# An attention and quantized feed-forward block: weight codes stored as 2-byte words of every fourth row, and VectorE's reciprocals, products and causal masks moved in its order

## The chip, the cores and the metric

The kernel runs on all 8 cores of one Trainium2 chip, each core on one of 8 batch elements of 2048 x 1024. A time is that of the slowest core, in microseconds of the device. The engines are TensorE (PE, matmuls; PEld its weight loads), VectorE (DVE), ScalarE (ACT), GpSimd (POOL) and SyncE (SP); here the last two mostly issue DMAs, and ScalarE issues a few.

## What is computed

```python
xn = layernorm(x)                              # x: 2048 x 1024 on each core
# attention: 16 heads of 64, causal, with a linear position bias per head
scores = q @ k.T / 8 + slope[h] * (kpos - qpos)      # -inf where kpos > qpos
attn = softmax(scores) @ v @ w_out + b_out
# feed-forward, on xn, with weights rounded to {-1, 0, 1} / scale(w) and
# activations rounded to 8 bits per row:
gate = silu(bitlinear(xn, w_gate)); up = bitlinear(xn, w_up)      # 1024 -> 4096
y = x + attn + bitlinear(gate * up, w_down)                       # 4096 -> 1024
```

The scale of a weight matrix is one over the mean of its absolute values, so each of the three matrices (4 M values, 16 MB) is read twice: once for the mean, once to be turned into codes.

## The kernel before

Everything is written by hand for five instruction streams that meet at semaphores; each engine's queue is in order. There are four stages.

*Layer norm and V.* For each of 16 tiles of 128 rows VectorE computes statistics and a row's scale (`dve_stats`, `dve_amax`, `dve_rstd`), ScalarE normalizes and quantizes, VectorE subtracts the rounding constant (two instructions a tile, one for each half of an interleaved order), transposes the pairs of bf16 as 4-byte words in 32 x 32 blocks and SyncE stores the result in `s_n`. TensorE transposes the normalized rows and computes V; the first Q and K are projected here too.

*Attention.* Heads go in eight pairs in the order of `SEQ`, queries in two halves: 16 groups. A step is one block of 128 keys against 512 queries, for both heads of the pair. For each step TensorE makes scores, ScalarE exponentials, VectorE zeroes the causal triangle where there is one (`dve_mask`), and three steps later TensorE multiplies by V (`pe_pv`). Between these come projections of Q and K for the next pair, in half groups, into one bank that VectorE must empty (`dve_qk`) before the next may begin. The sums of the exponentials stand in row 65 of an output. At the end of a group GpSimd spreads them over partitions (`nsum`), VectorE takes the reciprocals (`nrec`), GpSimd stores them and loads them back broadcast over 64 partitions (`nbc`, into one buffer, which needs the products before to be done), and VectorE multiplies (`nmul`).

In the same stage the feed-forward weights pass by in chunks of 128 rows, six buffers ahead. ScalarE adds up absolute values (`act_abs`, the unneeded values go to a scrap tile), and when a matrix's mean is known VectorE turns chunk by chunk into 1-byte codes (`dve_code`): clip, scale to fp8, and a 32 x 32 transpose of 4-byte words; SyncE stores each chunk in scratch memory (`sp_codes`) and later loads a whole matrix transposed (`sp_wT`), in runs of 128 bytes. Two of the three matrices are coded here; w_down is coded between the `dve_up` of tiles 4 to 11 of the feed-forward stage.

All this stands in one list, `ORDER`, written by `attn_order`; each engine walks through it and does its own events. A planner keeps a time `now` of its own, the sum of modelled step times, and puts norm events in when they are due and weight units in as the modelled time allows. The lines for the norm events of group i are

```python
first = max(now, norm[-1][0] - 12.0 if norm else 0.0)
norm += [(first + 10.0, ("nrec", i)), (first + 10.0, ("nbc", i)),
         (first + 22.0, ("nmul", i, 0)), (first + 23.0, ("nmul", i, 1))]
```

VectorE does the mask of a step at the step's `score` event.

*Output projection*, 16 tiles. *Feed-forward*: for each of 16 tiles TensorE runs 64 matmuls for gate and 64 for up (L605) into a ring of six banks; ScalarE applies silu, VectorE multiplies (`dve_up`, L954) and quantizes the row (`dve_quant`), GpSimd stores the result in `s_n2`. Twelve tiles later (`LAG`) SyncE loads it transposed into one of two tiles `n2T`, TensorE runs 64 down matmuls (L623), and VectorE adds the residuals (`dve_y`), which SyncE has loaded into `acc` and `xr`. The matmul of half a down tile waits for VectorE's sums of the tile before.

## Time and profile before

| | |
|---|---|
| median of 3 runs | 1378.48 us (1378.34 to 1379.33) |
| profiled execution | 1381.99 us, span 1380.4 us on core 4 |
| span of the 8 cores | 1361.2 to 1380.4 us |
| busy on core 4 | PE 1210.6 us (88%), DVE 793.8 (58%), ACT 529.6 (38%), POOL 120.5 (9%) |
| DMA packets | 349001, of which 290144 under 512 bytes |

The span runs from the first to the last instruction of the slowest core; the device's time holds some 1.6 us more. A busy share is a mean over stages that differ, so the stages are looked at one by one. Attention lasts on core 4 from 137 to 588 us, the output projection to 657, the feed-forward stage to the end. Idle time is told with what ended it; where several were awaited, with the last.

### The profile page before, as it was taken

The numbers are of one execution on the slowest core, as the hardware profiler recorded it, in microseconds if no ns is written. First come the engines' busy times: TensorE is split into PE (matmuls) and PEld (weight loads), VectorE is DVE, ScalarE is ACT, GpSimd is POOL, SyncE is SP. The second block draws the span as 40 slices with busy tenths as digits, with TensorE's granted clock in tenths as the row PEclk, the third lists the DMA queues.
The fourth block names the chain that finished last, engine by engine and source line by source line (L and its number), as shares of the span: only waits on it lengthen the run. The fifth ranks groups of instructions, "written<-read, shape, count | busy, mean of one in ns | idle before, by whom it ended". The sixth has DMA issues, their size and how long they took to land.

```text
span 1380.4 us, 19536 instructions; the slowest of 8 cores (1361.2 to 1380.4 us)
## 1 busy us (share of the span) xinstructions
PE 1210.6 (88%) x5265; PEld 485.4 (35%) x5304; DVE 793.8 (58%) x1423; ACT 529.6 (38%) x957; POOL 120.5 (9%) x171
## 2 busy tenths in 40 slices
PE   2879787777878887799999999999998999999996
PEld 1333232222322222233444344444443444344342
DVE  6884443675676888321266588888874534511121
ACT  3665798658676666611455211122110011000000
POOL 3211010121111011000000000000000000000000
PEclk9999898989988987799999999999999999999998
DMA  9467895867786678979666437476449134487783
GB/s 184 118 171 159 214 231 148 230 174 200 222 210 216 187 198 187 137 158 207 250 190 188 141 119 174 133 178 120 133 96 196 45 91 107 107 183 170 168 196 77
DMA packets 349001, 228.22 MB, mean 165 GB/s; under 512 B 290144, under 2 KB 304864, under 8 KB 348896
## 3 DMA queue, kind: packets, MB, share of 16 engines
q1 hardware_dynamic: 315696, 176.35, 52.1%
q0 software_dynamic: 30896, 42.23, 13.7%
q10 hardware_dynamic: 2304, 8.39, 1.8%
q8 instruction: 49, 0.80, 0.3%
q14 instruction: 56, 0.46, 0.1%
HBM read 184.72 MB, written 50.46 MB: 170 GB/s over the span
## 4 chain that ended last, share of the span: by engine, by line
PE 62%; DVE 13%; DMA 9%; issue 8%; ACT 5%; SPq 2%; DVEq 1%; POOL 0%; ACTq 0%; POOLq 0%
PE pb L605 30%; PE pb L623 15%; PE pb L681 5%; DMA ar<-s_rec 4%; PE pb L584 4%; ACT ar L805 3%; PE pb L713 3%; PE pb L697 3%; DMA s_rec<-ar 2%; DVE ar L1030 2%; DVE ar L1032 1%; DMA ar<-s_n 1%; PE pb L552 1%; SPq L483 1%; DVE ar L912 1%
## 5 line engine op out<-in xcount | busy, mean ns | idle before, releaser
L605 PE MATMUL pb<-ar 128*128 128x512 fp8e4 x2048 | 462.9, 387 | 0.9 <-DVE ar L876 0.9
L805 ACT ACTIVATE ar<-pb,ar 128x512 bf16<-128x512 f32 (+3 forms) x522 | 264.5, 606 | 128.7 <-PE pb L697 127.9
L605 PEld LDWEIGHTS pb<-ar 128*128 128x128 bf16 x2048 | 196.4, 96 | 265.9 <-issue 1.6
L623 PE MATMUL pb<-ar 128*128 128x512 fp8e4 x1024 | 233.5, 388 | 12.5 <-DMA ar<-s_n 9.6
L780 ACT ACTIVATE ar<-pb,ar 128x512 f32<-128x512 f32 x128 | 88.0, 688 | 377.4 <-PE pb L605 375.5
L681 PE MATMUL pb<-ar 128*128 128x512 bf16 x487 | 140.0, 415 | 45.0 <-DVE ar L1057 20.1
L954 DVE SCALAR_TENSOR_TENSOR ar<-pb,ar 128x512 f32<-128x512 f32 x128 | 94.2, 741 | 129.9 <-PE pb L605 129.2
L713 PE MATMUL pb<-ar 128*65 128x512 bf16 (+3 forms) x502 | 145.1, 374 | 26.0 <-DVE ar L1048 19.1
L623 PEld LDWEIGHTS pb<-ar 128*128 128x128 bf16 x1024 | 98.3, 96 | 147.2 <-issue 17.8
L697 PE MATMUL pb<-ar 64*128 64x512 bf16 (+3 forms) x502 | 118.4, 371 | 21.4 <-ACT ar L805 16.7
L792 ACT ACTIVATE ar<-ar 128x1024 bf16<-128x1024 f32 x96 | 103.2, 1075 | 1.9 <-DMA ar<-w_down 1.9
L1000 DVE SCALAR_TENSOR_TENSOR ar<-pb,ar 128x512 f32<-128x512 f32 x32 | 23.7, 750 | 123.2 <-PE pb L623 122.3
L713 PEld LDWEIGHTS pb<-ar 128*65 128x65 bf16 x502 | 51.6, 119 | 92.1 <-issue 67.7
L681 PEld LDWEIGHTS pb<-ar 128*128 128x128 bf16 x512 | 43.4, 102 | 104.9 <-issue 75.2
L1032 DVE TENSOR_SCALAR ar<-ar 128x1024 fp8e4<-128x1024 f32 x96 | 72.5, 755 | 10.3
L697 PEld LDWEIGHTS pb<-ar 64*128 64x128 bf16 x502 | 33.1, 94 | 128.7 <-issue 124.5
L1030 DVE TENSOR_SCALAR ar<-ar 128x1024 f32<-128x1024 f32 x96 | 77.3, 805 | 0.7
L1048 DVE TENSOR_TENSOR ar<-ar 128x128 bf16<-128x128 bf16 x256 | 47.0, 216 | 51.6 <-ACT ar L805 48.9
L1106 POOL DMA_DIRECT2D s_n<-ar x32 | 24.2, 757 | 548.8 <-DVE ar L987 548.8
L964 DVE TENSOR_REDUCE ar<-ar 128x1 f32<-128x4096 f32 x16 | 70.4, 4398 | 0.7
L904 DVE TENSOR_TENSOR ar<-ar 64x1024 bf16<-64x1024 f32 x32 | 38.9, 1216 | 45.8 <-DMA ar<-s_rec 45.2
L552 PE MATMUL pb<-ar 128*128 128x512 bf16 x248 | 64.3, 403 | 0.5 <-issue 0.2
(85 smaller groups left out, 765.8 us busy)
## 6 DMA issues: line engine op xcount, KB each, us to landing
ar<-w_gate SPq DMA_DIRECT2D x64, 512.0 KB, 5.4
ar<-w_up SPq DMA_DIRECT2D x64, 512.0 KB, 5.2
ar<-w_down SPq DMA_DIRECT2D x64, 512.0 KB, 5.9
ar<-x SPq DMA_DIRECT2D x32, 512.0 KB, 5.1
s_n<-ar POOLq DMA_DIRECT2D x32, 512.0 KB, 6.0
ar<-s_n SPq DMA_DIRECT2D x64, 256.0 KB, 7.5
ar<-s_rec POOLq DMA_DIRECT2D x32, 256.0 KB, 6.9
s_acc<-ar ACTq DMA_DIRECT2D x16, 512.0 KB, 7.6
```

The source lines that it names most:

```text
L552: e.matmul(self.P[k % 4][:], self.xnfm[:, 2048 * c + 128 * t:2048 * c + 128 * t + 128], self.wv[:, 1024 * c + 512 * half:1024 * c + 512 * ...
L605: ins = e.matmul(self.P[g % 6][:], nT[t % 4][:, c // 4, c % 4 // 2, c % 2], codes[:, c // 4, c % 4, 512 * oc:512 * oc + 512], start=(c == ...
L623: ins = e.matmul(self.P[6 + half][:], n2T[s % 2][:, c // 4, c % 4 // 2, c % 2], md[:, c // 4, c % 4, 512 * half:512 * half + 512], start=( ...
L681: ins = e.matmul(self.P[proj_bank(hp, qk)][:], self.wqk[hp % 2][:, 1024 * qk + 128 * c:1024 * qk + 128 * c + 128], self.xnfm[:, 2048 * c + ...
L697: e.matmul(self.P[at["bank"]][0:128, 0:z - a], self.k_fm[hp % 2][64 * loc:64 * loc + 64, 128 * ki:128 * ki + 128], self.q_fm[hp % 2][64 * ...
L713: e.matmul(self.P[HBANK[self.chain[(hp, loc, j)] % 3]][0:65, a:z], self.v_sb[:, 1040 * ki + 65 * h:1040 * ki + 65 * h + 65], self.p_sb[loc ...
L780: e.activation(out=self.h2[t % 2][:, 512 * oc:512 * oc + 512], in_=self.P[(16 * t + oc) % 6][:], func=AF.Silu, scale=self.dqg[:, t:t + 1]) ...
L792: e.activation(out=self.junk, in_=self.wqb[n % NB], func=AF.Abs, accum_out=self.accs[:, r:r + 1]).then_inc(self.act["act_abs"], 1)
L805: ins = e.activation(out=self.p_sb[loc][at["ring"]][:, q0 - 512 * j:q1 - 512 * j], in_=self.P[at["bank"]][0:128, q0 - st["wlo"]:q1 - st["w ...
L954: e.scalar_tensor_tensor(out=hs[:, 512 * oc:512 * oc + 512], in0=self.P[(16 * t + 8 + oc) % 6][:], scalar=self.dqu[:, t:t + 1], in1=hs[:, ...
L1030: own.inc(e.tensor_scalar(out=chunk, in0=chunk, scalar1=self.mav[w], scalar2=self.nmv[w], op0=ALU.min, op1=ALU.max))
L1032: own.inc(e.tensor_scalar(out=self.cq.bitcast(F8), in0=chunk, scalar1=self.wsv[w], scalar2=None, op0=ALU.mult, saturate=False))
```

## The change

Codes: chunk (t, m) of a weight matrix is now rows 512 t + 4 p + m, p from 0 to 127. VectorE transposes pairs of codes as 2-byte words and writes them 8 bytes apart, so that four chunks fill one tile with four neighbouring rows side by side. There are two such tiles of 2048 words; a store takes place every fourth chunk, and loads go in runs of 256 bytes. The fitting order of `n` and `n2` is a plain one, so that the two subtractions become one, and TensorE reads codes 2 bytes apart rather than 4. The sums of absolute values write back to the chunk. `bv_row` moves into the tiles of the codes, which are not in use yet.

Order: masks get events of their own, one step behind the scores and behind that step's weight units. Reciprocals and their broadcast are due at 6 planner units after the group rather than 10, products at 26 rather than 22. The first broadcast also waits for the stores of `s_n`.

n2T: six tiles instead of two, the four new ones in the space of the gate codes once these are used; from tile 6 on they are loaded three tiles ahead, behind the residuals.

```diff
@@ attn_order
                         order.append(("score", s, qh, loc) + key)
+                        scored.append(("mask", s, qh, loc) + key)
...
+                while scored[0][4:] != key:
+                    order.append(scored.pop(0))
                 if si >= 3:
                     pv(s, qh, keys[si - 3])
+            order += scored
+            scored = []
...
-                first = max(now, norm[-1][0] - 12.0 if norm else 0.0)
-                norm += [(first + 10.0, ("nrec", i)), (first + 10.0, ("nbc", i)),
-                         (first + 22.0, ("nmul", i, 0)), (first + 23.0, ("nmul", i, 1))]
+                first = max(now, norm[-1][0] - 16.0 if norm else 0.0)
+                norm += [(now + 6.0, ("nrec", i)), (now + 6.0, ("nbc", i)),
+                         (first + 26.0, ("nmul", i, 0)), (first + 27.0, ("nmul", i, 1))]
+                norm.sort(key=lambda entry: entry[0])
@@ layout
-        self.wsrc = [self.w_gate.rearrange("(t p) f -> t p f", p=128),
+        self.wsrc = [self.w_gate.rearrange("(t p m) f -> t m p f", p=128, m=4),
...
-        self.wqm = [b(WS + 512 * i, 512) for i in range(4)]
-        self.junk = b(WS + 2048, 1024)
+        self.wqm = [b(WS + 2048 * i, 2048) for i in range(2)]
...
-        self.n2T = [b(OU + 4096 * i, 4096) for i in range(2)]
+        self.n2T = [b(OU + 4096 * i, 4096) for i in range(2)] + [b(X + 4096 * i, 4096) for i in range(4)]
@@ sync
             if s >= 0:
-                e.wait_ge(self.d["d_n2s0"], 16 * (s + 1))
-                e.wait_ge(self.d["d_n2s1"], 16 * (s + 1))
-                if s >= 2:
-                    e.wait_ge(self.pe["pe_down"], 2 * (s - 1))
...
+                if s < 6:
+                    self.sp_n2T(e, s)
...
                 e.dma_start(out=self.xr[par], in_=xv[s]).then_inc(self.d["d_res%d" % par], 16)
+                if s == 5:
+                    for ahead in (6, 7, 8):
+                        self.sp_n2T(e, ahead)
+                elif s > 5 and s + 3 < NT:
+                    self.sp_n2T(e, s + 3)
@@ sp_codes
-        for done in range(self.stored, upto):
-            w, c = divmod(done, 32)
-            e.wait_ge(self.dve["dve_code"], done + 1)
-            e.dma_start(out=self.wdst[w][c],
-                        in_=self.wqm[done % 4].bitcast(I32)).then_inc(self.d["d_code%d" % (done % 4)], 16)
+        for g in range(self.stored // 4, upto // 4):
+            w, c = divmod(g, 8)
+            e.wait_ge(self.dve["dve_code"], 4 * g + 4)
+            e.dma_start(out=self.wdst[w][c], in_=self.wqm[g % 2]).then_inc(self.d["d_code%d" % (g % 2)], 16)
@@ new functions
+def n2T_at(s):
+    return s % 2 if s < 6 else (s - 4) % 6
...
+    def sp_n2T(self, e, s):
+        at = n2T_at(s)
+        e.wait_ge(self.d["d_n2s0"], 16 * (s + 1))
+        e.wait_ge(self.d["d_n2s1"], 16 * (s + 1))
+        if 2 <= s < 6:
+            e.wait_ge(self.pe["pe_down"], 2 * (s - 1))
+        elif 6 <= s < 10:
+            e.wait_ge(self.pe["pe_gate"], 8 * NT)
+        elif s >= 10:
+            e.wait_ge(self.pe["pe_down"], 2 * (s - 5))
...
@@ act_abs
-        e.activation(out=self.junk, in_=self.wqb[n % NB], func=AF.Abs,
+        e.activation(out=self.wqb[n % NB], in_=self.wqb[n % NB], func=AF.Abs,
@@ dve_code
-        if done >= 4:
-            e.wait_ge(self.d["d_code%d" % (done % 4)], 16 * (done // 4))
-        e.transpose(out=self.wqm[done % 4].bitcast(I32), in_=self.cq.bitcast(I32)).then_inc(self.dve["dve_code"], 1)
+        g, m = divmod(done, 4)
+        if g >= 2:
+            e.wait_ge(self.d["d_code%d" % (g % 2)], 16 * (g // 2))
+        e.transpose(out=self.wqm[g % 2].rearrange("p (j k m) -> p m j k", k=32, m=4)[:, m],
+                    in_=self.cq.rearrange("p (j k) -> p j k", k=32)).then_inc(self.dve["dve_code"], 1)
@@ dve_quant (and alike in layer norm)
-            for h in range(2):
-                own.inc(e.tensor_scalar(out=self.nq2.rearrange("t (c h p l) -> t h c p l", c=4, h=2, l=2)[:, h],
-                                        in0=hs[:, 2048 * hf:2048 * hf + 2048].rearrange("t (c p h l) -> t h c p l", c=4, h=2, l=2)[:, h],
-                                        scalar1=MAGIC, scalar2=None, op0=ALU.subtract))
+            own.inc(e.tensor_scalar(out=self.nq2, in0=hs[:, 2048 * hf:2048 * hf + 2048], scalar1=MAGIC, scalar2=None,
+                                    op0=ALU.subtract))
@@ gp_nbc
         if i > 0:
             e.wait_ge(self.dve["dve_norm"], 2 * i)
+        else:
+            for half in range(2):
+                e.wait_ge(self.d["d_n%d" % half], 16 * 8)
```

## Rows read from the trace of the kernel before

**Rows 1.** The chain that ended last: start us, us, what; merged pieces.
```profile
257.86 5.89 DMA s_rec<-ar
265.09 9.86 DMA ar<-s_rec
...
789.37 217.92 PE pb L605 x968
```

**Rows 2.** Core 4 by stretch of attention: engines' busy us, granted clock, DMA.
```profile
137.00:223.00 86.00, 63.47 (x276) 24.18 (x280) 34.96 (x92) 74.28 (x165) 11.34 (x19) 0.89 0.89 219
223.00:440.00 217.00, 167.87 (x712) 61.04 (x726) 145.69 (x312) 154.22 (x304) 31.59 (x46) 0.90 0.73 199
440.00:572.00 132.00, 102.19 (x395) 33.28 (x401) 101.33 (x209) 78.44 (x149) 14.08 (x20) 0.81 0.81 183
```

**Rows 3.** Waits of PE in attention, 137 to 588: total us, times, longest.
```profile
PE pb L681 <- DVE ar L1057: 20.1, 14, 3.6
PE pb L713 <- DVE ar L1048: 19.1, 11, 8.0
...
PE pb L681 <- DVE ar L1060: 15.3, 9, 8.1
```

**Rows 4.** Waits of DVE: two rows of 137:588, then one of 789:1033.
```profile
DVE ar L1048 <- ACT ar L805: 48.9, 68, 3.4
DVE ar L904 <- DMA ar<-s_rec: 45.2, 10, 9.4
...
DVE ar L954 <- PE pb L605: 11.8, 9, 3.5
```

**Rows 5.** DVE in order of time: start, us, instruction, idle before and releaser.
```profile
257.04 0.25 DVE L898 RECIPROCAL ar<-ar 128x16 f32<-128x16 f32 x1
...
275.11 2.47 DVE L904 TENSOR_TENSOR ar<-ar 64x1024 bf16<-64x1024 f32 x2 [5.01 <-DMA ar<-s_rec]
...
1013.14 0.45 DVE L1037 STREAM_TRANSPOSE ar<-ar 128x256 int32<-128x256 int32 x1 [6.95 <-DMA s_md<-ar]
```

**Rows 6.** PE in order of time, behind three pauses.
```profile
281.44 1.48 PE L681 MATMUL pb<-ar 128*128 128x512 bf16 x3 [8.07 <-DVE ar L1060]
...
1043.15 16.31 PE L623 MATMUL pb<-ar 128*128 128x512 fp8e4 x64 [6.87 <-DMA ar<-s_n]
...
1310.09 28.96 PE L623 MATMUL pb<-ar 128*128 128x512 fp8e4 x128 [1.94 <-DMA ar<-s_n]
```

**Rows 7.** Groups by line and shape, whole span: busy us, mean ns, idle before.
```profile
L1037 DVE STREAM_TRANSPOSE ar<-ar 128x256 int32<-128x256 int32 x96 | 42.7, 445 | 23.2 <-DVE ar L1032 15.8 <-DMA s_md<-ar 7.0
L981 DVE TENSOR_SCALAR ar<-ar 128x1024 bf16<-128x1024 f32 x64 | 41.5, 690 | 4.5 <-DVE ar L973 2.8
L987 DVE STREAM_TRANSPOSE ar<-ar 128x1024 int32<-128x1024 int32 x32 | 39.9, 1245 | 5.4 <-DVE ar L981 5.2
...
L740 ACT CAST ar<-pb 128x512 bf16<-128x512 f32 x32 | 17.4, 594 | 4.7 <-PE pb L555 4.7
L833 DVE TENSOR_SCALAR ar<-ar 128x512 bf16<-128x512 f32 x32 | 12.2, 423 | 0.2
L765 ACT COPY ar<-pb 128x512 f32<-128x512 f32 x16 | 9.4, 586 | 59.2 <-PE pb L587 59.2
L898 DVE RECIPROCAL ar<-ar 128x16 f32<-128x16 f32 x16 | 3.9, 242 | 0.0
L818 DVE MEMSET ar<- 128x256 bf16 x1 | 0.3, 272 | 0.9 <-issue 0.9
```

**Rows 8.** SP's DMA issues in order of time: start, us of issuing, count.
```profile
1018.91 7.83 SPq L472 DMA_DIRECT2D ar<-s_md  x4
1026.88 11.93 SPq L483 DMA_DIRECT2D ar<-s_n  x4
...
1206.40 8.52 SPq L483 DMA_DIRECT2D ar<-s_n  x4
1215.02 3.40 SPq L492 DMA_DIRECT2D ar<-s_acc  x1
```

More of the change, by code:

```diff
@@ L130, in attn_order @@
              for s in range(8) for qh in range(2)}
-    projs, now = 0, 0.0
+    projs, now, scored = 0, 0.0, []
     def proj(s):
@@ L476, in sync @@
                 par = s % 2
-                e.wait_ge(self.d["d_n2s0"], 16 * (s + 1))
-                e.wait_ge(self.d["d_n2s1"], 16 * (s + 1))
-                if s >= 2:
-                    e.wait_ge(self.pe["pe_down"], 2 * (s - 1))
-                n2v = self.s_n2.rearrange("(t b i) (w q k) -> t q i w b k", b=4, i=32, q=4, k=32)
-                for q in range(4):
-                    e.dma_start(out=self.n2T[par].bitcast(I32)[32 * q:32 * q + 32, :].rearrange("i (w b k) -> i w b k", b=4, k=32),
-                                in_=n2v[s, q]).then_inc(self.d["d_n2T%d" % par], 16)
+                if s < 6:
+                    self.sp_n2T(e, s)
                 if s < 2:
@@ L507, in sp_codes @@
     def sp_codes(self, e, upto):
[L509 to L514 removed]
+        for g in range(self.stored // 4, upto // 4):
+            w, c = divmod(g, 8)
+            e.wait_ge(self.dve["dve_code"], 4 * g + 4)
+            e.dma_start(out=self.wdst[w][c], in_=self.wqm[g % 2]).then_inc(self.d["d_code%d" % (g % 2)], 16)
+        self.stored = max(self.stored, upto // 4 * 4)
     def sp_codes_stored(self, e, n):
         self.sp_codes(e, n)
[L518 to L519 removed]
+        for i in range(2):
+            e.wait_ge(self.d["d_code%d" % i], 2 * n)
+    def sp_n2T(self, e, s):
[8 more added lines that the diff above has]
+            e.wait_ge(self.pe["pe_down"], 2 * (s - 5))
+        n2v = self.s_n2.rearrange("(t b i) (w q k) -> t q i w b k", b=4, i=32, q=4, k=32)
+        for q in range(4):
+            e.dma_start(out=self.n2T[at].bitcast(I32)[32 * q:32 * q + 32, :].rearrange("i (w b k) -> i w b k", b=4, k=32),
+                        in_=n2v[s, q]).then_inc(self.d["d_n2T%d" % at], 16)
     def sp_nT(self, e, t):
@@ L529, in sp_wT @@
     def sp_wT(self, e, codes, stored, q, sem):
-        e.dma_start(out=codes.bitcast(I32)[32 * q:32 * q + 32, :].rearrange("i (c g k) -> i c g k", c=2, k=32),
-                    in_=stored.rearrange("(g i) (c q k) -> q i c g k", i=32, q=4, k=32)[q]).then_inc(self.d[sem], 16)
+        e.dma_start(out=codes[32 * q:32 * q + 32, :].rearrange("i (c g r) -> i c g r", c=4, r=128),
+                    in_=stored.rearrange("(g i) (c q r) -> q i c g r", i=32, q=4, r=128)[q]).then_inc(self.d[sem], 16)
     def tensor(self, e):
@@ L588, in tensor @@
                          start=False, stop=True).then_inc(self.pe["pe_out"], 1)
-        mg = self.mg.bitcast(F8).rearrange("p (c t o) -> p c o t", c=2, o=4)
-        mu = self.mu.bitcast(F8).rearrange("p (c t o) -> p c o t", c=2, o=4)
-        md = self.md.bitcast(F8).rearrange("p (c t o) -> p c o t", c=8, o=4)
-        nT = [tile.rearrange("p (c h t l) -> p c h l t", c=2, h=2, l=2) for tile in self.nT]
-        n2T = [tile.rearrange("p (c h t l) -> p c h l t", c=8, h=2, l=2) for tile in self.n2T]
+        mg = self.mg.bitcast(F8).rearrange("p (c t o) -> p c o t", c=4, o=2)
+        mu = self.mu.bitcast(F8).rearrange("p (c t o) -> p c o t", c=4, o=2)
+        md = self.md.bitcast(F8).rearrange("p (c t o) -> p c o t", c=16, o=2)
+        nT = [tile.rearrange("p (c t o) -> p c o t", c=4, o=2) for tile in self.nT]
+        n2T = [tile.rearrange("p (c t o) -> p c o t", c=16, o=2) for tile in self.n2T]
         for t in range(NT + LAG):
@@ L604, in tensor @@
                         for c in range(ND):
-                            ins = e.matmul(self.P[g % 6][:], nT[t % 4][:, c // 4, c % 4 // 2, c % 2],
-                                           codes[:, c // 4, c % 4, 512 * oc:512 * oc + 512],
+                            ins = e.matmul(self.P[g % 6][:], nT[t % 4][:, c // 2, c % 2],
+                                           codes[:, c // 2, c % 2, 512 * oc:512 * oc + 512],
                                            start=(c == 0), stop=(c == ND - 1))
@@ L617, in tensor @@
                     e.wait_ge(self.dve["dve_wsv"], 3)
-                e.wait_ge(self.d["d_n2T%d" % (s % 2)], 64 * (s // 2 + 1))
+                e.wait_ge(self.d["d_n2T%d" % n2T_at(s)], 64 * sum(n2T_at(i) == n2T_at(s) for i in range(s + 1)))
                 for half in range(2):
@@ L622, in tensor @@
                     for c in range(NO):
-                        ins = e.matmul(self.P[6 + half][:], n2T[s % 2][:, c // 4, c % 4 // 2, c % 2],
-                                       md[:, c // 4, c % 4, 512 * half:512 * half + 512],
+                        ins = e.matmul(self.P[6 + half][:], n2T[n2T_at(s)][:, c // 2, c % 2],
+                                       md[:, c // 2, c % 2, 512 * half:512 * half + 512],
                                        start=(c == 0), stop=(c == NO - 1))
@@ L831, in vector @@
                     e.wait_ge(self.dve["dve_nb"], t)
[L832 to L835 removed]
+                own.inc(e.tensor_scalar(out=self.nq, in0=self.xt[t % 4], scalar1=MAGIC, scalar2=None, op0=ALU.subtract))
                 own.settled(e)
@@ L849, in vector @@
         for ev in ORDER:
-            if ev[0] == "score":
+            if ev[0] == "mask":
                 self.dve_mask(e, ev[1:])
```

37 lines of the change are left out of this document (15 added, 22 removed).

## The prediction

> **What bounds the kernel now.** I read the stages first, then who waits for whom in the worst stage, then the order of time around the longest waits, and last the price of single instructions.
>
> The stages of core 4, the slowest, show where TensorE is not full. In the feed-forward stage it runs matmuls of 512 columns back to back, 968 in 217.92 us, or 225 ns each [rows 1]; at 2.4 GHz 512 columns are 213 ns, so little can be had there. Attention, 137 to 588 us, is different [rows 2]. From 137 to 223 ScalarE is busy 74.28 of 86 us: it bounds that stretch. From 223 to 440 and from 440 to 572 no engine is full, and TensorE's granted clock means 0.90 and 0.81: its upper level (2.4 GHz) with spells at the lower (1.2 GHz) behind pauses. From 440 on VectorE has 101.33 of 132 us to do, the most of any engine but TensorE.
>
> The table of waits says why. Three rows put 20.1, 19.1 and 15.3 us of TensorE's idle time in attention, 54.5 together, down to VectorE: the evacuations of the Q and K projections (L1057, L1060) and the causal masks (L1048) come late [rows 3]. VectorE itself stands still 48.9 us in 68 waits for ScalarE's exponentials, and 45.2 us in 10 waits for the DMA that brings the reciprocals (L904) [rows 4]. As its queue is in order, each such wait holds the evacuations and masks behind it. One place shows the whole chain: the reciprocals are made at 257.04 [rows 5], the store takes 5.89 us and the broadcast load 9.86 [rows 1], the product that waited 5.01 us ends near 277.6 [rows 5], and TensorE, whose next projection wants its bank back, restarts at 281.44 after 8.07 us idle [rows 6].
>
> **The parts, and what each is worth.**
>
> *Reciprocals sooner, products later.* From 257.04 to 275.0 the path takes 18 us. The planner leaves 12 of its units between reciprocal and product; evaluating its own arithmetic, attention is 352 units and lasts 451 us, so a unit is 1.28 us and 12 are 15.4 us: too few. The new due times are 6 and 26, so 20 units, 25.6 us, or 23.8 if attention shrinks to some 418 us. That covers 18 us, and the 45.2 us should go. Two things could take some back. A load of one product's reciprocals waits for the product before; the new rule keeps products 10 units apart or more, and with the planner's times they come out at least 13 apart, 17 us against the 9.86 of the load. And the reciprocal at 6 units, 7.7 us, may now come before its sums; its own path is evacuation, GpSimd's issue, and a small DMA, for which the comparable store took 5.89. I allow half a microsecond for each of 15: 8 us back.
>
> *Masks a step later.* A mask now stands behind the next step's exponentials rather than its own, with the code work between. What remains is the flush at the end of each of the 16 groups, and the ScalarE-bound stretch, where VectorE's wait is no loss. I take half: 24 of the 48.9 us. Behind a late mask stands the second matmul of attention, three steps on; its margin falls from three steps to two.
>
> *Codes in 2-byte words.* The 4-byte transposes cost 445 ns for 256 elements and 1245 for 1024 [rows 7]: 1.042 ns an element and 178 ns fixed. The new one moves 512 elements and writes each 2 bytes 8 bytes from the last. At the same pace it takes 178 + 533 = 712 ns, 0.267 more. No row shows a 2-byte transpose. From below, two elements at a time would be 445 ns, nothing added. From above, the nearest row of a strided 2-byte write is the memset of every 65th element, 272 ns for 256 [rows 7], no slower than 1.06 ns an element; so stepping costs nothing there, but a memset reads nothing, and I keep two and three slots for an element (1.245 and 1.78 us) for the rivals. I take 712 ns: 64 codes in attention add 17 us to VectorE. In the feed-forward tiles 4 to 11 four codes a tile add 1.07 us; VectorE waits 11.8 us there for TensorE [rows 4], over eight tiles 1.4 each, so it fits.
>
> A rule of the Trainium skill speaks against this part. Its page "Vector Engine (DVE) Microarchitecture Reference", section 5.2, says that a port streams at full rate only over runs of at least two adjacent 4-byte words, and lists 1.71 ns a column for a destination that hops at every element and 2.50 for one stepping 24 words. By that, an estimate, the transpose takes 1.05 to 1.46 us. The memset row does not bear the rule out, but it is another instruction.
>
> *What attention gains.* VectorE is relieved of 45.2 + 24 - 8 - 17 = 44 us out of 94.1 us of waits. TensorE's 54.5 us of idle time came from those waits; in proportion 0.47 x 54.5 = 26 us go. The clock lost 217 x 0.10 + 132 x 0.19 = 47 us of full-speed time [rows 2]; much of that lay in pauses, so I let 7 us come back. Attention: -33 us. Bounds: -15 if most stalls only change their name, and -70 if all 54.5 and a third of the clock return.
>
> *Fewer, longer DMAs of codes.* Stores go from 96 to 24, and the loads back go in runs of 256 bytes, half as many. That meets one place on the path: before the first down tile VectorE stood 6.95 us for a free code buffer [rows 5], SyncE needed 7.83 us to issue the last loads of w_down codes and 11.93 for the first n2T tile [rows 8], and TensorE restarted at 1043.15 after 6.87 us [rows 6]. With two buffers of four chunks the wait for a buffer is gone, but the last store is four times as large; half the packets make the 7.83 about 4. From SyncE's 1018.91 to 1043.0 are 24.1 us for 16,384 runs; 12,288 make 18, starting a microsecond or two sooner: landed near 1036, when TensorE arrives. I take -6 (0 to -7).
>
> *Six n2T tiles.* In the tail TensorE waited 1.94 us at 1310.09 for a tile [rows 6], and a bit more elsewhere: at most -3. But after tile 5 SyncE issues three tiles in a row, 8.52 us each, and then the residual loads, 3.40 and more [rows 8]. The loads for tile 6 then go out about 25 us late, near 1231, and the sum they feed near 1238, with TensorE ready at 1235: a new pause of 3 to 4 us, made good once. Net +1 (-3 to +6).
>
> *Merged subtractions.* Two of 512 at 423 ns become one of 1024 at 690 [rows 7]: at most 156 ns for each of 16 tiles, less because the two overlap: -1 us in layer norm, which VectorE paces. In the feed-forward stage it is off the path.
>
> *At nothing:* absolute values written in place as f32: copies of one shape take 594 ns into bf16 and 586 into f32 [rows 7]. Weight rows 16 KB apart: loaded six chunks ahead. The denser moving operand: 225 against 213 ns leaves 12 ns x 3072 = 37 us at the most, but nothing in the row ties that to stride, so I take 0.
>
> Sum: -33 - 6 + 1 - 1 = -39. The profiled execution took 1382.0 us (span 1380.4): 1343. The runs' median is 1378.48, 0.25% lower: **1339.5 us**.
>
> **Rivals.**
>
> *Two slots for a written element* (1.245 us, 0.8 more). Then 32 codes add 26 us to each code stretch. In 223 to 440 VectorE has room (145.69 of 217) and some 12 us of gain stay; in 440 to 572 101.33 + 26 leave none. The feed-forward tiles overrun by (3.2 - 1.4) x 8 = 14 us, of which five free banks of 1.8 us absorb 9, and the pause before the first down tile stays: +5. Result about 1371. Against it: the memset row. For it speaks the rule of the Trainium skill named above, on the page "Vector Engine (DVE) Microarchitecture Reference".
>
> *On the other side: three slots or more* (1.78 us, 1.33 more). 440 to 572 holds 144 us of VectorE work, some 15 more than now; the other stretch keeps -5; the feed-forward overrun is 31 - 9 = 22. Together about +30: 1409. It decides from about 1.45 us a transpose on.
>
> *VectorE stays the brake although its waits go*: masks with two steps' margin behind 2.5 us codes, and 110 us of work in the 132 us stretch. Then only the early stretch gains, -18 in attention: 1355.
>
> *More comes back*: all 54.5 us and a third of the clock, -70 in attention: 1303.
>
> *The waits move, not go*: reciprocals stand 3 us for their sums, 15 x 3 = 45 us, as much as was taken away. Then some 5 us are left: 1374. Against it: VectorE's idle time before the reciprocals is 0.0 now [rows 7].
>
> **How the numbers follow.** Forecast 0.49 (its own range 1322 to 1352), two slots 0.17, three or more 0.08, VectorE the brake 0.11, more back 0.11, waits moved 0.04. A measurement of this kernel tells about 0.2%, 2.8 us, from no change. Faster: all of the forecast, the brake and the larger gain, most of two slots and of the moved waits, 0.86; same 0.05; slower 0.09. The range 1312 to 1372 leaves out three slots, the far end of two slots, and more than half of the larger gain: about 0.2.
>
> **What would show it.** The transpose's row: 712 ns, or 1.0 us and up. The wait of L904's successor for s_rec: under 8 us, or still tens. Masks' wait for exponentials: about half. The three TensorE rows: under 30 us together, and the clock of the two later stretches above 0.9. Before the first down tile: no pause over 2 us. In the tail: one pause near 3 us at tile 7. The prediction is wrong if attention still takes 440 us or more, above all by the transpose's price, or if the new prefetch holds the residual loads again and again.

## The result: 2.7% slower, and where the time went

The changed kernel takes 1417.7 us (1416.6 and 1418.9), against 1378.9 for the kernel before beside it: a ratio of 1.0273 (95% interval 1.0228 to 1.0318). Executions in which the cores of a die ran at a lower clock are left out, here and in the table of experiments. The profiled execution took 1418.9 us, its span 1417.3 us on core 6. The forecast was 1339.5, and the range to 1372 did not hold it.

Stage by stage, as a mean over the eight cores (each core's first feed-forward matmul, first down matmul, end of the last gate or up matmul, and end of span, from its own row of time):

| us | before | after | difference |
|---|---|---|---|
| start to first feed-forward matmul (layer norm, attention, output projection) | 649.0 | 681.7 | +32.7 |
| from there to the first down matmul | 384.4 | 384.2 | -0.2 |
| from there to the last gate or up matmul | 131.5 | 126.5 | -5.0 |
| from there to the end | 207.0 | 210.7 | +3.7 |
| sum | 1372.0 | 1403.1 | +31.1 |

On such a mean two executions differ by some 4 us: up to the tail (the work behind the last gate or up matmul) the third experiment is this same kernel, and its first row reads 686.0.

The same stretches as in [rows 2], now of core 6 (busy us of PE, PEld, DVE, ACT, POOL with counts, then the granted clock of TensorE, the DMA share and GB/s):

```profile
137.00:223.00 86.00, 67.66 (x294) 24.77 (x292) 35.34 (x98) 74.62 (x166) 12.24 (x19) 0.88 0.89 228
223.00:440.00 217.00, 174.85 (x716) 60.07 (x714) 161.33 (x298) 151.46 (x300) 32.64 (x46) 0.90 0.72 193
440.00:572.00 132.00, 89.73 (x349) 29.26 (x348) 115.45 (x196) 66.38 (x127) 10.92 (x17) 0.82 0.60 164
```

VectorE's work grows by 15.6 us in the second and 14.1 in the third stretch, and in the third TensorE does 12 us less. On this core the clock is what it was; as a mean over the eight cores, 137 to 580 us, it is 0.86 against 0.89. The waits of the two engines in attention, 137 to 615 us (total us, times, longest), answer to [rows 3] and the first part of [rows 4]:

```profile
PE pb L738 <- DVE ar L1070: 47.8, 29, 8.7
DVE ar L1079 <- PE pb L706: 41.4, 15, 10.2
DVE ar L1082 <- PE pb L706: 34.9, 19, 5.9
DVE ar L1070 <- ACT ar L830: 17.7, 25, 3.9
PE pb L706 <- DVE ar L1079: 16.1, 11, 5.2
DVE ar L920 <- DMA ar<-ar: 9.7, 5, 4.4
PE pb L706 <- DVE ar L1082: 6.8, 8, 1.8
DVE ar L926 <- DMA ar<-s_rec: 4.6, 1, 4.6
```

Before, VectorE waited 27.6 us for TensorE's projections (core 4, 137 to 588 us):

```profile
DVE ar L1060 <- PE pb L681: 14.9, 12, 3.9
DVE ar L1057 <- PE pb L681: 12.7, 9, 3.0
```

The wait for the broadcast reciprocals is all but gone, 45.2 to 4.6, and that of the masks for exponentials fell from 48.9 to 17.7, more than the half that was forecast. But TensorE's wait for masks (L738, was L713) rose from 19.1 to 47.8, and VectorE now waits 76.3 us for the projections (L1079 and L1082). The groups by shape say what fills VectorE (busy us, mean ns), beside [rows 7]:

```profile
L1058 DVE STREAM_TRANSPOSE ar<-ar 128x512 bf16<-128x512 bf16 x96 | 126.7, 1320 | 17.2 <-DVE ar L1052 16.4
L817 ACT ACTIVATE ar<-ar 128x1024 f32<-128x1024 f32 x96 | 102.9, 1072 | 0.0
L1002 DVE TENSOR_SCALAR ar<-ar 128x2048 bf16<-128x2048 f32 x32 | 39.3, 1227 | 4.5 <-DVE ar L995 2.8
```

The transpose takes 1320 ns, not the 712 of the forecast; 445 was the price before. In the feed-forward stage two things meet. First a row of the chain (start, us), then of the waits TensorE's longest for VectorE, 789 to 1073 us:

```profile
684.88 110.68 PE pb L630 x512
```

```profile
PE pb L630 <- DVE ar L976: 11.1, 18, 1.0
```

A matmul takes 110.68 / 512 = 216 ns, where [rows 1] has 225; and TensorE stands 18 times for VectorE, which it did not do before: the four codes of a tile now overrun the time that VectorE has (experiment e2 takes that price away). The gain and the loss cancel: 384.2 against 384.4 us.

Then the pauses that answer to [rows 6], and SyncE's issues beside [rows 8] (start, us of issuing, count):

```profile
1072.23 16.01 PE L648 MATMUL pb<-ar 128*128 128x512 fp8e4 x64 [6.64 <-DMA ar<-s_n]
1271.90 44.48 PE L648 MATMUL pb<-ar 128*128 128x512 fp8e4 x192 [12.90 <-DVE ar L1020]
1361.79 43.29 PE L648 MATMUL pb<-ar 128*128 128x512 fp8e4 x192 [2.27 <-DVE ar L1020]
```

```profile
1050.59 3.60 SPq L484 DMA_DIRECT2D ar<-s_md  x4
1054.34 12.50 SPq L543 DMA_DIRECT2D ar<-s_n  x4
...
1226.07 32.44 SPq L543 DMA_DIRECT2D ar<-s_n  x12
1258.61 2.18 SPq L497 DMA_DIRECT2D ar<-s_acc  x1
```

The last loads of w_down codes are issued in 3.60 us instead of 7.83, but TensorE still stands before the first down tile, 6.64 us here, and 4.8 in the mean of the cores against 5.1 before. Three n2T tiles in a row keep SyncE for 32.44 us, the residual loads follow at 1258.61, and TensorE stands 12.90 us for the sum they feed. VectorE's wait for residuals in the tail, of after (1200 to 1417 us) and then of before (1180 to 1380):

```profile
DVE ar L1014 <- DMA ar<-x: 100.3, 8, 23.4
```

```profile
DVE ar L994 <- DMA ar<-x: 26.1, 9, 6.1
```

### The profile page after: what moved, and what is told of

Same layout as the page of the kernel before. It is cut to its first block, busy times and chain, and to the rows that moved or that the text cites. A ratio compares the mean times of both kernels' runs of the same rounds, so it can differ in the third digit from the quotient of the medians.

```text
span 1417.3 us, 19369 instructions; the slowest of 8 cores (1393.5 to 1417.3 us)
## 1 busy us (share of the span) xinstructions
PE 1211.5 (85%) x5304; PEld 491.4 (35%) x5304; DVE 857.5 (61%) x1375; ACT 529.0 (37%) x957; POOL 119.6 (8%) x171
## 4 chain that ended last, share of the span: by engine, by line
PE 44%; DVE 24%; issue 12%; SPq 10%; ACT 4%; DMA 4%; DVEq 1%; POOL 0%; ACTq 0%; POOLq 0%
PE pb L630 15%; SPq L543 8%; PE pb L648 7%; PE pb L706 6%; PE pb L738 5%; PE pb L609 4%; PE pb L722 4%; DVE ar L1052 3%; DVE ar L1050 3%; DVE ar L986 2%; ACT ar L830 2%; DVE ar L976 2%; DMA ar<-x 2%; PE pb L577 2%; SPq L497 1%
## 5 line engine op out<-in xcount | busy, mean ns | idle before, releaser
L630 PE MATMUL pb<-ar 128*128 128x512 fp8e4 x2048 | 449.6, 381 | 12.2 <-DVE ar L976 11.1
L630 PEld LDWEIGHTS pb<-ar 128*128 128x128 bf16 x2048 | 199.3, 98 | 260.9 <-issue 27.0
L648 PE MATMUL pb<-ar 128*128 128x512 fp8e4 x1024 | 230.9, 389 | 26.2 <-DVE ar L1020 19.5
L738 PE MATMUL pb<-ar 128*65 128x512 bf16 (+3 forms) x502 | 151.4, 378 | 59.1 <-DVE ar L1070 47.8
L706 PE MATMUL pb<-ar 128*128 128x512 bf16 x512 | 147.8, 420 | 23.2 <-DVE ar L1079 16.1
L976 DVE SCALAR_TENSOR_TENSOR ar<-pb,ar 128x512 f32<-128x512 f32 x128 | 91.1, 734 | 113.9 <-PE pb L630 113.9
L648 PEld LDWEIGHTS pb<-ar 128*128 128x128 bf16 x1024 | 101.6, 100 | 155.0 <-issue 40.5
L1058 DVE STREAM_TRANSPOSE ar<-ar 128x512 bf16<-128x512 bf16 x96 | 126.7, 1320 | 17.2 <-DVE ar L1052 16.4
L722 PE MATMUL pb<-ar 64*128 64x512 bf16 (+3 forms) x502 | 118.9, 379 | 18.6 <-ACT ar L830 16.0
L817 ACT ACTIVATE ar<-ar 128x1024 f32<-128x1024 f32 x96 | 102.9, 1072 | 0.0
L738 PEld LDWEIGHTS pb<-ar 128*65 128x65 bf16 x502 | 51.7, 118 | 133.1 <-issue 107.5
L1014 DVE TENSOR_TENSOR ar<-ar 128x1024 f32<-128x1024 f32 x16 | 19.6, 1225 | 101.7 <-DMA ar<-x 100.3
L706 PEld LDWEIGHTS pb<-ar 128*128 128x128 bf16 x512 | 43.4, 102 | 90.2 <-issue 60.0
L577 PE MATMUL pb<-ar 128*128 128x512 bf16 x256 | 66.1, 405 | 0.0
L609 PE MATMUL pb<-ar 128*128 128x512 bf16 x256 | 60.8, 380 | 0.1
```

Of the source, the lines that this page charges most:

```text
L609: e.matmul(self.P[2 + k % 4][:], self.afm[c][:, 128 * t:128 * t + 128], self.wo[:, 1024 * c + 512 * half:1024 * c + 512 * half + 512], sta ...
L630: ins = e.matmul(self.P[g % 6][:], nT[t % 4][:, c // 2, c % 2], codes[:, c // 2, c % 2, 512 * oc:512 * oc + 512], start=(c == 0), stop=(c ...
L648: ins = e.matmul(self.P[6 + half][:], n2T[n2T_at(s)][:, c // 2, c % 2], md[:, c // 2, c % 2, 512 * half:512 * half + 512], start=(c == 0), ...
L706: ins = e.matmul(self.P[proj_bank(hp, qk)][:], self.wqk[hp % 2][:, 1024 * qk + 128 * c:1024 * qk + 128 * c + 128], self.xnfm[:, 2048 * c + ...
L722: e.matmul(self.P[at["bank"]][0:128, 0:z - a], self.k_fm[hp % 2][64 * loc:64 * loc + 64, 128 * ki:128 * ki + 128], self.q_fm[hp % 2][64 * ...
L738: e.matmul(self.P[HBANK[self.chain[(hp, loc, j)] % 3]][0:65, a:z], self.v_sb[:, 1040 * ki + 65 * h:1040 * ki + 65 * h + 65], self.p_sb[loc ...
```

## The experiments

This was the theory after the result: the transpose's write, 8 bytes from element to element, is the price, and the three loads in a row cost some 10 us more; against them stands a gain of TensorE's denser operand (codes 2 bytes apart rather than 4). Its rivals were that the order itself loses, or that a 2-byte transpose is dear in any form. Ratios are to the kernel before, run on the same chip, with 95% intervals.

| run | median us | ratio | to first feed-forward matmul, mean of cores |
|---|---|---|---|
| e1 order alone, on before | 1376.8 | 0.9999 (0.9979 to 1.0018) | 645.2 |
| e2 changed, transpose writes side by side | 1382.8 | 1.0029 (1.0003 to 1.0055) | 664.3 |
| e3 changed, old tail | 1404.7 | 1.0200 (1.0153 to 1.0246) | 686.0 |
| e4 denser operand alone, on before | 1359.7 | 0.9856 (0.9818 to 0.9895) | 648.4 |
| e5 earlier reciprocals with later products, on before | 1369.6 | 0.9935 (0.9907 to 0.9963) | 637.5 |
| e6 masks alone, on before | 1373.2 | 0.9965 (0.9942 to 0.9987) | 646.8 |
| e7 products alone, on before | 1365.7 | 0.9903 (0.9867 to 0.9938) | 636.4 |
| e8 changed, pairs by a 4-byte transpose, old tail | 1351.7 | 0.9796 (0.9736 to 0.9856) | 650.9 |
| e9 as e8, of the order only the products | 1339.9 | 0.9753 (0.9687 to 0.9819) | 636.7 |
| e10 as e9, with later masks | 1345.0 | 0.9739 (0.9691 to 0.9786) | 638.0 |
| e11 as e9, products later still | 1347.8 | 0.9783 (0.9757 to 0.9808) | 645.4 |
| e12 as e9, n2T one tile ahead behind the residuals | 1338.9 | 0.9723 (0.9688 to 0.9758) | 636.6 |
| e13 masks and products, on before | 1367.0 | 0.9900 (0.9856 to 0.9943) | 638.4 |
| e14 whole order, reciprocals at 8, on before | 1374.2 | 0.9954 (0.9927 to 0.9981) | 645.1 |
| e15 changed, transpose steps 4 bytes | 1382.0 (one) | | 662.2 |

**e1, order alone.** The hunks of `attn_order`, of the `mask` event and of `gp_nbc`, and nothing else, on the kernel before.

> The kernel before with only the order in attention changed: reciprocals due sooner, products later, masks a step later; codes, transposes, tiles and tail as before. Theory (the loss comes from the transpose, 1320 ns against 445, 96 times): without it the order gives what the prediction wanted of it, attention of 451 us falls by 25 to 45 us, 1335 to 1355 us in all, and VectorE's wait for the broadcast reciprocals is under 8 us. Rival (the later masks are themselves the loss: in the changed kernel TensorE waits 47.8 us for them, 19.1 before): 1375 us or more, with TensorE's wait for masks above 40 us here too.

It gives nothing: the gain of the theory does not come. The time lies in the rival's range, but the rival's sign does not come either: TensorE's wait for masks is 31.5 us, not above 40. Its waits, 137 to 590 us (core 2):

```profile
DVE ar L1066 <- PE pb L687: 38.3, 21, 4.4
PE pb L719 <- DVE ar L1054: 31.5, 23, 4.7
DVE ar L1063 <- PE pb L687: 31.5, 16, 3.5
DVE ar L1054 <- ACT ar L811: 19.2, 30, 3.7
DVE ar L904 <- DMA ar<-ar: 19.1, 7, 7.1
PE pb L687 <- DVE ar L1063: 16.2, 9, 6.6
DVE ar L910 <- DMA ar<-s_rec: 4.4, 1, 4.4
```

As a mean over the eight cores, 137 to 580 us, VectorE's waits for ScalarE and DMAs fall from 89.0 to 42.8 us, its waits for TensorE rise from 43.8 to 91.1, and TensorE's waits for VectorE go from 71.3 to 66.8 only. VectorE got 46 us, and spent them waiting for matmuls; TensorE's stalls for late evacuations fell, those for late masks rose.

**e2, dense write, and e15, step of 4 bytes.** The written view of the transpose:

```diff
-  self.wqm[g % 2].rearrange("p (j k m) -> p m j k", k=32, m=4)[:, m]
+  self.wqm[g % 2].rearrange("p (m j k) -> p m j k", k=32, m=4)[:, m]                        # e2
+  self.wqm[g % 2].rearrange("p (h j k m) -> p h m j k", h=2, k=32, m=2)[:, m // 2, m % 2]   # e15
```

> The changed kernel with one edit: the 2-byte transpose writes its 512 elements side by side in its quarter of the tile instead of 8 bytes apart, so the rows of codes stand in another order and the feed-forward result is another one; the work is the same in kind and amount. Theory (the step of 8 bytes between written elements is the price): the transpose falls from 1320 ns to some 700, attention comes back by 25 us or more, 1365 to 1385 us in all. Rival (a 2-byte transpose costs 2.2 ns an element however it writes): 1250 ns or more and within 5 us of 1418.9.

> The changed kernel with the 2-byte transpose writing every second 2-byte word (4 bytes apart) instead of every fourth (8 bytes apart); the codes stand in another order, so the feed-forward result is another one. Steps of 2 and 8 bytes took 711 and 1320 ns. Theory (any hop between written elements costs the same): 1300 ns or more. Rival (the price grows with the step): 800 to 1100 ns.

The transpose's own row in e2, and then in e15 (ns: least, median, most; first and last start in us):

```profile
L1058 DVE STREAM_TRANSPOSE ar<-ar x96: 711/711/712, 226.9 to 1015.3; 128x512 bf16<-128x512 bf16 x96
```

```profile
L1058 DVE STREAM_TRANSPOSE ar<-ar x96: 747/754/764, 224.5 to 1013.1; 128x512 bf16<-128x512 bf16 x96
```

So 2-byte elements are not dear as such; the step is: 711, 754 and 1320 ns for 2, 4 and 8 bytes. Neither expectation for 4 bytes held: it is nearly free. The dense write brings back 17.4 us before the feed-forward stage (681.7 to 664.3; the theory wanted 25 or more) and 16.2 in it (384.2 to 368.0 up to the first down matmul). That takes the changed kernel back to the time of the kernel before (1.0029), not below it: e1 is at 645.2, 19.1 us earlier than e2. e2 also has the very price that the prediction took for the transpose, and still lies 43 us above its forecast.

**e3, the old tail.** Two n2T tiles, each loaded before its residuals, as before.

```diff
-    return s % 2 if s < 6 else (s - 4) % 6
+    return s % 2
-                if s == 5:
-                    for ahead in (6, 7, 8):
-                        self.sp_n2T(e, ahead)
-                elif s > 5 and s + 3 < NT:
-                    self.sp_n2T(e, s + 3)
```

> The changed kernel with the two n2T tiles and the order of loads of the kernel before; all else as changed. Theory (three tiles loaded in a row, 32.4 us of issuing, hold the residual loads up, and VectorE then waits for residuals up to 23.4 us): the tail from the last gate to the end falls from 201.6 us to 186 to 190, about 1405 us in all. Rival (the tail is longer for the late VectorE work before it): the tail stays above 197 us, within 4 us of 1418.9.

It takes 1404.7 us, as the theory said, and the pause of 12.90 us is away; what is left of TensorE's pauses behind the last gate:

```profile
1222.43 55.41 PE L638 MATMUL pb<-ar 128*128 128x512 fp8e4 x256 [3.15 <-DVE ar L1010]
1279.57 110.67 PE L638 MATMUL pb<-ar 128*128 128x512 fp8e4 x512 [1.73 <-DMA ar<-s_n]
```

Its tail takes 200.7 us in the mean, against 210.7 in the changed kernel.

**e4, the denser operand.**

```diff
-  mg = self.mg.bitcast(F8).rearrange("p (c t o) -> p c o t", c=2, o=4)
+  mg = self.mg.bitcast(F8).rearrange("p (c t o) -> p c o t", c=4, o=2)     # mu alike, md with c=16
```

> The kernel before with one edit: TensorE reads the codes of the three weight matrices 2 bytes apart instead of 4, which takes them in another order, so the feed-forward result is another one; count, shape and order of the matmuls are the same. Theory (the denser moving operand is what took a matmul of 512 columns from 225.1 to 215.8 ns): 9.3 ns x 3072 = 28 us less at most, some of it given back where VectorE bounds: 1350 to 1362 us. Rival (the matmul is faster for what goes on beside it, not for its operand): 225 ns and 1376 to 1381 us.

The first feed-forward matmuls of before, then of e4:

```profile
657.66 118.02 PE L605 MATMUL pb<-ar 128*128 128x512 fp8e4 x520 [0.94 <-DVE ar L876]
```

```profile
654.14 112.39 PE L605 MATMUL pb<-ar 128*128 128x512 fp8e4 x520 [0.94 <-DVE ar L876]
```

The same 520 recorded matmuls take 5.63 us less, at the same place. The theory holds: the whole kernel gains 17 to 20 us, and the three rows from the first feed-forward matmul on give 24.6 of the 28 (370.4, 126.6 and 201.3 us). TensorE's pauses for n2T tiles took some back, 9.0 us against 7.9 in the mean of the cores; where the rest went was not tried.

**e5, e6, e7: the order in parts.** e5 has the `norm` lines (reciprocals and products) and `gp_nbc` of the change, e6 the masks, e7 only the products:

```diff
-                first = max(now, norm[-1][0] - 12.0 if norm else 0.0)
+                first = max(now, norm[-1][0] - 16.0 if norm else 0.0)
-                         (first + 22.0, ("nmul", i, 0)), (first + 23.0, ("nmul", i, 1))]
+                         (first + 26.0, ("nmul", i, 0)), (first + 27.0, ("nmul", i, 1))]
```

> The kernel before with only reciprocals and products moved; the masks stay at their own step. With the masks moved as well this gained nothing (1.000), although VectorE's 45.2 us of waiting for the broadcast reciprocals were gone. Theory (the later masks eat what the reciprocals give: TensorE waited 31.5 us for them, 19.1 before): alone it comes out at 1355 to 1368 us, with VectorE's wait for the broadcast under 8 us. Rival (the reciprocals now stand for their sums, 19.1 us, and what is gone before one instruction of VectorE comes back before another): 1373 to 1381 us.

> The kernel before with only the masks a step later. Theory (they eat what the reciprocals give): 1384 to 1396 us, TensorE's wait for masks above 30 us. Rival (the masks' place is as good as free in time, for what VectorE no longer waits for exponentials it does codes and evacuations): 1372 to 1381 us.

> The kernel before with the products alone due 4 planner units later (26 and 27 instead of 22 and 23); reciprocals stay at 10, masks as before. The broadcast is awaited by 4 units less, some 5 us, of waits that were 4.5 us in the mean. Theory (VectorE's waits for the broadcast do hold TensorE up, and the reciprocals at 6 spoil it by waiting for sums): 1355 to 1368 us and no wait for sums above 3 us. Rival (VectorE's waits are not what TensorE's time hangs on): 1373 to 1381 us although the wait for the broadcast falls under 15 us.

Each of the three gains; e5, which holds e7's products too, gains no more than they do, and came out between its theory and its rival. Its theory, that later masks eat the gain, fails in e6: masks alone are 0.35% faster, although TensorE's wait for them is 31.4 us there. The products alone have the lowest ratio. Waits of e7, 137 to 590 us:

```profile
PE pb L681 <- DVE ar L1057: 21.2, 16, 2.7
DVE ar L904 <- DMA ar<-s_rec: 18.8, 3, 10.9
PE pb L713 <- DVE ar L1048: 8.8, 9, 2.3
```

There is no wait of VectorE for sums, masks come in time (8.8 us against 19.1), and it takes 12.6 us less up to the feed-forward stage.

What these runs gain goes with TensorE's waits and not with VectorE's. As means over the cores, 137 to 580 us, VectorE's waits for ScalarE and DMAs fall by 46 (e1), 21 (e5), 32 (e6), 26 (e7) and 57 us (e13, below). TensorE's waits for VectorE fall by 4.5, 8.3, 4.8, 7.3 and 9.9 us, and the feed-forward stage begins 3.8, 11.5, 2.2, 12.6 and 10.6 us earlier.

**e8, pairs.** The scaling interleaves two chunks, and one 4-byte transpose takes both; old tail.

```diff
+        scaled = e.tensor_scalar(out=self.cq.bitcast(F8).rearrange("p (j m o) -> p m j o", m=2, o=2)[:, m], in0=chunk..., ...)
+        if m == 0: return
+        e.transpose(out=self.wqm[g % 3].bitcast(I32), in_=self.cq.bitcast(I32))
```

> The changed kernel with the codes of two chunks (not four) interleaved by the scaling instruction, which writes each pair of codes 4 bytes from the last, and then one 4-byte transpose of 512 elements for both; TensorE still reads codes 2 bytes apart; loads of codes in runs of 128 bytes; tail as in the kernel before. A row of the kernel before has a 4-byte transpose of 512 elements at 712 ns, so a chunk costs 356 ns where it was 445 before and 1320 in the changed kernel, if the scaling stays at 755 to 770 ns. Theory (the transpose's price and the tail are all that is wrong with the change, the operand's step is its gain): 1345 to 1362 us. Rivals: the scaling pays for the step of 4 bytes instead, 1.5 us and more, 1385 us or above; or order and loads keep a loss of their own, 1365 to 1385 us.

The two groups by shape (busy us, mean ns):

```profile
L1043 DVE TENSOR_SCALAR ar<-ar 128x1024 fp8e4<-128x1024 f32 x96 | 74.1, 771 | 10.7 <-DVE ar L1040 0.5
L1053 DVE STREAM_TRANSPOSE ar<-ar 128x512 int32<-128x512 int32 x48 | 34.2, 712 | 8.5 <-DVE ar L1043 8.2
```

The scaling pays next to nothing for its step of 4 bytes (771 ns; 755 before), and a chunk's transpose costs 356 ns. TensorE still reads codes 2 bytes apart. The kernel is 2.0% faster than before: it has the denser operand of the change without its price.

**e9 to e12: what adds up.** e9 takes pairs, the old tail and e7's order. e10 adds the masks, e11 sets the products to 30 and 31, e12 has six n2T tiles with

```diff
-                if s == 5:
-                    for ahead in (6, 7, 8):
-                        self.sp_n2T(e, ahead)
-                elif s > 5 and s + 3 < NT:
-                    self.sp_n2T(e, s + 3)
+                if 5 <= s < NT - 1:
+                    self.sp_n2T(e, s + 1)
```

> Codes in pairs with a 4-byte transpose, two n2T tiles, and of the order only the products 4 units later (masks at their own step, reciprocals at 10). If the parts add up, the pairs' 0.980 (which holds an order worth 1.000) times the products' 0.990 gives 0.970, 1338 us; theory: 1333 to 1344 us. Rival (attention has one spare that both use up): 1347 to 1355 us.

> As the kernel with pairs and later products, and the masks a step later as well. Later masks alone gave 0.9965, early reciprocals with later products alone 0.9935, both together 0.9999. Theory (what spoils the two together is the reciprocals due at 6 units that stand for their sums; without these the masks give their part): 2 to 8 us faster than without the masks. Rival (later masks spoil any order in which VectorE no longer waits for the broadcast, since the matmul behind the mask then waits): 5 to 15 us slower than without, TensorE's wait for masks 25 us or more.

> As the kernel with pairs and later products, the products due at 30 and 31 units instead of 26 and 27. With 26 there were 18.8 us of waiting for the broadcast left, three times, up to 10.9. Theory (VectorE's wait for the broadcast still holds TensorE up): it falls under 8 us and 3 to 10 us are gained. Rival (what is left of the wait is off the path, or it is the load that waits for the product before): within 2 us of the kernel with 26.

> As the kernel with pairs and later products, with the six n2T tiles of the changed kernel but one tile loaded ahead at a time, always behind the residuals of the tile before (not three tiles in a row). Theory (the six tiles did harm only because three loads in a row stood ahead of residual loads): no wait of VectorE for residuals above 3 us that TensorE waits for, the waits for n2T after the last gate (some 5 us) gone, 2 to 6 us faster than with two tiles. Rival (SyncE's issuing, 8 to 11 us for a tile and some 3 for residuals against 14 us of matmuls, is the limit in either order): within 2 us.

e9's interval takes in both the theory's 0.970 and the product of e4 and e7, 0.9856 x 0.9903 = 0.976; up to the feed-forward stage it is at 636.7, e7 without pairs at 636.4, so the cheaper transposes gave attention nothing. Masks are worth nothing either way beside later products (e10). e11's theory fails: the wait for the broadcast fell from 18.6 to 7.6 us in the mean of the cores, but the feed-forward stage begins 8.7 us later. TensorE's waits for VectorE rise there from 64.6 to 71.2 us; which work the later products hold up was not tried. In e12 TensorE no longer pauses for VectorE's sums in the tail, but for one pause behind the last gate that the kernel before has too (3.15 us, 2.71 there). So the six tiles did harm by the three loads in a row; a gain over two tiles is within the intervals. Its first two pauses behind the last gate, in order of time:

```profile
1150.63 98.57 PE L639 MATMUL pb<-ar 128*128 128x512 fp8e4 x448 [3.15 <-DVE ar L1011]
1251.42 13.97 PE L639 MATMUL pb<-ar 128*128 128x512 fp8e4 x64 [2.22 <-DMA ar<-s_n]
```

e9, e10 and e12 beat both kernels, by 2.5 to 2.8% against before.

**e13, e14: reciprocals or masks?** Both keep later masks and later products. e13 leaves reciprocals at 10 units (and with them the list of norm events unsorted, and the first broadcast without its wait for the stores of `s_n`), e14 sets them to 8.

```diff
-  norm += [(now + 6.0, ("nrec", i)), (now + 6.0, ("nbc", i)),
+  norm += [(first + 10.0, ("nrec", i)), (first + 10.0, ("nbc", i)),     # e13
+  norm += [(now + 8.0, ("nrec", i)), (now + 8.0, ("nbc", i)),           # e14
```

> The kernel before with masks a step later and products due 4 units later; reciprocals stay at 10 units, with the list of norm events in its old order. Against the kernel with the whole change of order (0.9999) this differs by the reciprocals at 6 units alone. Theory (the reciprocals at 6 units spoil the order by standing for their sums, 19.1 us, with masks and evacuations behind them): 0.986 to 0.991, as good as later products alone or better, and no wait for sums above 3 us. Rival (the later masks spoil it): 0.995 to 1.002.

> The whole change of order on the kernel before, with reciprocals due at 8 units after the group instead of 6. Theory (reciprocals that come before their sums spoil it): the wait for sums falls from 19.1 to under 10 us and the ratio lies between, 0.991 to 0.997. Rival (the masks spoil it): 0.998 to 1.002 as with 6.

With reciprocals at 6, 8 and 10 units the ratio is 0.9999, 0.9954 and 0.9900: beside later masks and products the early reciprocals spoil the order, and the masks do no harm without them. e8 and e10 differ by just the same edit, and they show it again: 650.9 against 638.0 us to the feed-forward stage. VectorE's wait for sums goes the same way, in the mean of the cores 13.8, 9.2 and 0 us. Here is e14's row among the waits (of its slowest core):

```profile
DVE ar L904 <- DMA ar<-ar: 8.9, 6, 3.8
```

Yet e14's attention ends no earlier than e1's (645.1 against 645.2), and without later masks the same early reciprocals cost little (e5 637.5, e7 636.4), although e5 waits 12.3 us for sums in the same mean. So their wait for sums alone is not the mechanism. Their place ahead of masks and evacuations, and the sorting, changed with it; which of these costs the time is not shown.

## Why the prediction was wrong, step by step

Two steps failed, and e2 parts them: with the transpose at the price that the prediction took it is at 1382.8 us. Of the 78 us between forecast and result some 35 are the transpose's step, and the other 43 are there without it: attention is further off than that, and the denser operand gives some back.

*Codes in 2-byte words: the failed step of the price, 35 us.* The prediction took 712 ns, the pace of the 4-byte transposes, with a strided memset, "the nearest row", as the ground for a step that costs nothing; dearer steps it kept for two rivals, at 0.17 and 0.08. The dense form is 711; the step made it 1320. A memset that steps 130 bytes reads nothing and writes 256 elements in 272 ns, and told nothing of a transpose that steps 8. The rule weighed there, of the Trainium skill's "Vector Engine (DVE) Microarchitecture Reference", section 5.2, agrees with all three rows: at steps of 2 and 4 bytes the words touched are adjacent, at 8 every second one is skipped. It gave an estimate of 1.05 to 1.46 us, and the trace has 1.32. Why the memset of the kernel before does not pay is not shown. The price came through twice: 17.4 us up to the feed-forward stage, where 64 x 0.609 = 39 us of VectorE's work were added against the dense form, and 16.2 in it. For the latter the prediction's own working gives the size: 4 x 0.875 = 3.5 us more a tile, against a spare of 1.4 that shrinks by 128 x 9.3 ns = 1.2 as TensorE gets faster, leaves 3.3 for each of 8 tiles, less the 9 us that free banks absorb: 17.

*What attention gains: the failed step with the larger price.* It turned VectorE's waits into TensorE's time "in proportion", 0.47 of 54.5 us, and with 7 us of clock made -33 of it. With the transposes at their forecast price e2 takes 15.3 us more up to the feed-forward stage (664.3 against 649.0), 48 us off. e1 has the relief and more (46 us, no added transposes) and moves that point by 3.8 us, no more than two executions differ. Both waits named did fall as told; VectorE then waited for TensorE, and TensorE for masks. A wait of an engine is not a stock that others draw on. Of the order the later products were the gain, 12.6 us in e7. Nor did the clock come back, 0.86 against 0.89 in the mean of the cores.

*Reciprocals sooner: their wait was sized 8 us, and is worse.* On core 2 of e1 they stand 19.1 us for their sums, 13.8 in the mean, and with later masks they cost most of what the order gives (e1 against e13). For the order the rival "the waits move, not go" was nearest, at 0.04: VectorE's waits moved to TensorE's matmuls, and less to the sums as it had it.

*What remains in attention.* Between e1 and e2 lie 19.1 us: dense transposes of 2-byte words (64 x 0.27 = 17 us more of VectorE), but also stores of four chunks and loads in other runs. The prediction had these 17 us and let them be covered. VectorE's wait for sums is 25.0 us in e2 against 13.8 in e1, so the early reciprocals may have a part in it. e8, with stores of two chunks and short transposes, is at 650.9, and e10, which is e8 without the early reciprocals, at 638.0, as e13 without pairs is at 638.4. So the values written in place, the merged subtractions and the new places of the weight rows cost nothing there. How the 19.1 us divide was not tried.

*Denser operand: sized 0, is -17 to -20.* The prediction had a bound of 37 us and set it aside, since no row tied the 12 ns to the step; e4 did.

*First down tile: -6 forecast, none came.* The loads of codes were halved as told (3.60 us). From their start to the first down matmul 18 us were forecast by the count of runs and 21.6 came (1050.59 to 1072.23; 24.1 before), since the n2T tile that follows them still took 12.50 us to issue (11.93 before). The pause was 5.1 us in the mean of the cores before and 4.8 after; it is 4.7 with dense writes (e2), and 2.1 to 2.7 with pairs (e8, e9, e12). What else sets it is not shown.

*Tail: +1 forecast, +10 measured in e3.* Mechanism and place were right: residual loads behind three tiles, foreseen at 25 us late near 1231. It was sized as "a new pause of 3 to 4 us"; one of 12.90 and several short ones came, as the three tiles took 32.44 us to issue, not 25.6.

*Merged subtractions and absolute values in place* went as told: 1227 ns for 2048 where two halves took 1380, and 1072 ns for the absolute values (1075 before). What layer norm gained by the former was not measured.

Together, in means over the cores: the order -3.8, dense words and all that came with them +19.1, the step +17.4 before the feed-forward stage and +16 in it against some -16 by the denser operand, -5.0 by it again up to the last gate, and +3.7 in the tail. That makes +31, and +37 on the slowest core.

## What to carry to other kernels

A strided write is priced by the step of its own instruction, and a row of another operation that steps is no bound for it; where a rule and a distant row disagree, that dispute deserves a large share of the chance, above all where the dearer price loads an engine that others wait for. Cutting an engine's waits is worth about what the waits of the bounding engine for it fall, and these can be followed only one by one: here 46 us less of VectorE's waiting gave 4, and 26 us less, of other waits, gave 12.6. And a bound set aside at nothing ("37 us at the most") is best priced by measuring that edit alone: it was the largest lasting gain, and a cheaper way to it (two chunks side by side, one 4-byte transpose) beat both kernels.

## What the runs showed of the hardware

- A VectorE transpose of 512 two-byte elements on 128 partitions takes 711 ns when it writes side by side, 754 with a step of 4 bytes and 1320 with one of 8. A transpose of 512 four-byte elements takes 712: here it pays by the element, so two codes more in each element cost nothing.
- A scaling into fp8 that writes 2 bytes in every 4 takes 771 ns, against 755 to 769 dense.
- TensorE took 216 ns for 512 columns of fp8 codes 2 bytes apart and 225 to 227 ns for codes 4 bytes apart (112.39 and 118.02 us for 520).
- SyncE took 7 to 13.5 us to issue the four loads of one n2T tile (before, eight cores; 9.4 in the median), and in the trace of the change nothing behind them in its queue went out in that time: after three tiles, 32.44 us, came the residual loads.
